# Going back to ScalarE's logarithm table only where the list needs it next

## The diff under test

After a gelu the table of the logarithm is loaded if, going round the list, a step that uses it comes before the next gelu. Before, it was loaded if the next step was anything but a gelu. Steps that are in neither group (`oa`, `nmt`, `sq...`, `qhi`, `khi`) are skipped in the search.

```diff
+NORM_STEPS = ("exp", "lnn", "lnz", "ln1", "ln2", "rsn", "rsz", "rs1", "rs2", "lnd", "rd")
...
+                def next_table(steps, i):
+
+                    for k in range(1, len(steps) + 1):
+                        step = steps[(i + k) % len(steps)][1][0]
+                        if step in ("gea", "geb"):
+                            return "gelu"
+                        if step in NORM_STEPS:
+                            return "norm"
+
...
                             evacs(act.activation(gl[p][:, j, :], ps[:, 0:N], ACT.Gelu, bias=bias_s[:, l2, 3 + j:4 + j]),
                                   at, r, d, p)
-                            if steps[(i + 1) % len(steps)][1][0] not in ("gea", "geb"):
+                            if next_table(steps, i) == "norm":
                                 act.preload_act_table_set(NORM_SET)
```

## The computation

```python
for i in range(DEPTH):
    y = layernorm(h, ln1_w[i], ln1_b[i])
    qkv = (y @ qkv_w[i] + qkv_b[i]).reshape(B, NTOK, 3, HEADS, hd)
    qkv = qkv.transpose(2, 0, 3, 1, 4)
    q, k, v = (qkv[0], qkv[1], qkv[2])
    attn = jax.nn.softmax(jnp.einsum('bhnd,bhmd->bhnm', q, k) * scale, axis=-1)
    o = jnp.einsum('bhnm,bhmd->bhnd', attn, v)
    o = o.transpose(0, 2, 1, 3).reshape(B, NTOK, DIM)
    h = h + (o @ proj_w[i] + proj_b[i])
    y = layernorm(h, ln2_w[i], ln2_b[i])
    y = jax.nn.gelu(y @ fc1_w[i] + fc1_b[i], approximate=False)
    h = h + (y @ fc2_w[i] + fc2_b[i])
```

## Baseline

| | |
|---|---|
| time, median of 3 (lowest to highest) | 6567.05 us (6566.55 to 6569.7) |
| the profiled execution | 6608.32 us, span 6606.5 us |
| TensorE busy | 5751.7 us, 87% |
| ScalarE busy | 5035.9 us, 76% |
| VectorE busy | 4263.2 us, 65% |
| granted TensorE clock, mean | 0.93 |

### Profiler output for the unedited kernel

How to read it: one execution, slowest core, us unless ns; L and a number is a source line. 1 busy time by engine, 2 the same in 40 slices (tenths; PEclk the granted TensorE clock), 3 DMA queues, 4 the chain that set the end, 5 groups by cost and what they waited for, 6 DMA issues and landing times. The chain is left out here.

```text
span 6606.5 us, 133765 instructions
## 1 busy us (share of the span) xinstructions
PE 5751.7 (87%) x42444; PEld 3280.2 (50%) x42444; DVE 4263.2 (65%) x8477; ACT 5035.9 (76%) x8291; POOL 841.9 (13%) x931
## 2 busy tenths in 40 slices
PE   4898899899889898898988888988988888979877
PEld 2444444444445444444444444444444444447676
DVE  6666767666766656666767566666666676734466
ACT  3787878787878878787979687878878787845544
POOL 1000000000000000000000000000000000004567
PEclk8999999999999989999999999999999998989889
DMA  1323232322222232323232232223232323244276
GB/s 56 89 61 90 64 89 62 86 64 69 80 74 77 66 79 63 91 65 85 65 88 63 67 83 74 74 64 88 61 89 61 91 64 84 65 99 115 83 211 180
DMA packets 548811, 541.40 MB, mean 82 GB/s; under 512 B 53932, under 2 KB 518183, under 8 KB 538854
## 3 DMA queue, kind: packets, MB, share of 16 engines
q1 hardware_dynamic: 533700, 505.64, 29.0%
q0 software_dynamic: 13088, 26.26, 1.1%
q10 hardware_dynamic: 1302, 0.29, 0.0%
HBM read 370.52 MB, written 160.81 MB: 80 GB/s over the span
## 5 line engine op out<-in xcount | busy, mean ns | idle before, releaser
L1091 DVE TENSOR_REDUCE nmax<-psA 69x4 f16<-69x788 f32 (+1 forms) x2058 | 1984.7, 972 | 772.1 <-PE psA L816 723.2
L960 ACT ACTIVATE prob<-psA 69x788 f32<-69x788 f32 (+1 forms) x2064 | 1651.0, 820 | 459.6 <-PE psA L829 340.9
L829 PE MATMUL psA<-qst,kst 65*128 65x197 f16 (+1 forms) x8256 | 1053.6, 258 | 168.5 <-DMA kst<-qk_dram 55.9
L1049 POOL TENSOR_TENSOR keo<-ksp,half_s 128x394 f16<-128x394 f16 x512 | 421.1, 844 | 5275.9 <-ACT ksp L996 5275.9
L829 PEld LDWEIGHTS psA<-qst,kst 65*128 65x128 f16 (+1 forms) x8256 | 712.6, 108 | 678.8 <-issue 366.4
L848 PE MATMUL psO<-prob,vals 128*32 128x197 f32 (+1 forms) x16512 | 927.5, 343 | 12.8 <-ACT prob L960 1.9
L816 PE MATMUL psA<-keo,qsp 32*128 32x394 f16 (+1 forms) x4112 | 684.7, 348 | 100.9 <-DVE nmax L1091 48.1
L858 PE MATMUL psD<-gl,fc_s 128*128 128x394 f32 x1040 | 491.2, 602 | 215.3 <-ACT gl L1021 215.2
L816 PEld LDWEIGHTS psA<-keo,qsp 32*128 32x128 f16 (+1 forms) x4112 | 205.4, 98 | 935.0 <-issue 616.8
L848 PEld LDWEIGHTS psO<-prob,vals 128*32 128x32 f32 (+1 forms) x16512 | 440.8, 111 | 319.3 <-issue 171.0
L858 PE MATMUL psD<-sq,mean_s 128*128 128x394 f32 x1302 | 580.9, 529 | 10.8 <-ACT sq L935 10.7
(11 more groups left out here) (201 smaller groups left out, 7349.8 us busy)
## 6 DMA issues: line engine op xcount, KB each, us to landing
qst<-qk_dram SPq DMA_DIRECT2D x514, 197.0 KB, 3.5
kst<-qk_dram SPq DMA_DIRECT2D x1028, 98.5 KB, 3.3
patches<-x SPq DMA_DIRECT2D x66, 1176.0 KB, 7.0
qk_dram<-ksp SPq DMA_DIRECT2D x256, 197.0 KB, 2.6
qk_dram<-qsp SPq DMA_DIRECT2D x256, 197.0 KB, 3.1
wpk<-wp SPq DMA_DIRECT2D x106, 321.0 KB
xin<-xs_dram SPq DMA_DIRECT2D x106, 132.0 KB
ho_dram<-ho SPq DMA_DIRECT2D x68, 197.0 KB, 3.8
```

The source lines that it names most:

```text
L829: last = pe.matmul(psA[0:tn, m, j // 2, (j % 2) * TOK:(j % 2 + 1) * TOK], kst[s][p][0:ONE_ROW + 1, 4 * g + j, b * TOK + t0:b * TOK + t0 + tn],
L960: act.activation(prob[0:tn, n % 4, :, :].rearrange("p (a c) n -> p a c n", c=2), psA[0:tn, slot_of(at, r, ("c", p, n)), :, 0:2 * TOK].rear ...
L1049: last = pool.tensor_tensor(keo[p][:, :, e, :], ksp[p][:, 0, :].rearrange("p (b t) -> p b t", b=IMG), half_s[:, e:e + 1].unsqueeze(2).to_b ...
L1091: dve.tensor_reduce(nmax[p][0:tn, b, t, 4 * g:4 * g + 4].rearrange("p (a c) -> p a c", c=2), psA[0:tn, slot_of(at, r, ("b", p, n)), :, 0:2 ...
```

## Measured

Run time went down by 3.8%.

The changed kernel takes 6308.43 us (median of 4; 6302.44 to 6336.75) against 6566.8 us (median of 4): a ratio of 0.9616, 95% interval 0.9586 to 0.9647, so 232 to 272 us less, 258 us by the medians. The profiled execution of the kernel before was 41 us above its median, so the two spans differ by more (294.6 us) than the times do.

What follows compares the result with a forecast made beforehand. It took TensorE, busiest at 87%, to be held at round ends by fc2's wait for ScalarE's second gelu; 2.8 us at 96 ends and 1 us at 16 gave 269 + 16 = 285 us, so 6282 us, range 6195 to 6375.

Steps and rivals of the forecast that it cites:

- What is removed: Between the two gelus of a round end, the middle two of four loads go: 2.57 us at 96 ends, about 1.28 at 16.
- What a load costs: On ScalarE around the two gelus at a round end, each table load takes 1.28 us.
- That all of it lies on the path: At round ends all 2.57 us count, as fc2's 99 waits for gelu total 215.2 us, 2.2 us each.
- The slow products behind the wait: On TensorE after fc2's wait, fc2 takes 2.39 us against 1.52, v 1.92 against 1.07: some 1.7 us an end.
- The sum: Over all round ends, 2.8 us at 96 and 1 us at 16: 269 + 16 = 285 us gained.
- two brakes: Against the gain at round ends: the DMA bringing nmT back, and VectorE's share of the chain to the projection; neither sized separately.
- The way to the other side: After gelu a, Identity forces its own load, four loads stay: 6567 us or some 5 above; same 0.05, slower 0.02.

## Review

### Why the prediction was right, and where its sum was off

**Main cause.** At 96 round ends two table loads of 1.28 us went from between the two gelus, and the second gelu (gelu b) and everything behind it in ScalarE's list came forward. Two chains start there and meet at the first score products of the round: gelu b to fc2 (the second product of the hidden layer) and v (the values) on TensorE, and gelu b to the copy of the negated maxima (nmT) and the DMA that brings it back. Both had to come forward. With the loads put back behind the second gelu, so that only gelu b and fc2 stayed early (v then waited for nmT's PSUM bank), the kernel took 6785.58 us; with all loads of the kernel before but nmT ahead of the second gelu, so that only the nmT chain was early, it took 6591.25 us against 6572.97 us. With both early it takes 6308.43 us. From the first load of a round's end to the score products it was 10.10 us and became 7.98 us, and a regular round fell from 38.87 to 36.45 us (means of 79 rounds in each trace).

**What is removed.** The prediction counted 2.57 us at 96 ends and 1.28 us at 16 wraps of the loop, where the gelu's load stays. The trace has 112 loads fewer back to the logarithm's table and 97 fewer of the gelu's. This was right, the one in the last part aside. It rested on the copy of the heads, an Identity, needing no table of its own; it ran between the gelus with no load in front. The Trainium skill's "ScalarE: Activation LUTs", section "Table sets: the hidden batching unit", says that cheap functions such as copy and identity are in every set; the trace agrees.

**What a load costs.** The prediction priced a load at the 1.28 us that it is busy. In the trace of the kernel before a load starts 0.02 us behind the instruction ahead of it, and the next one starts 0.01 us behind the load. The page "ScalarE: Activation LUTs" of the Trainium skill, section "What ACT_TABLE_LOAD costs", adds a drain of about 1.38 us and comes to 2.66 us for every switch. The trace does not agree, and it decides: the first gelu ends at 3116.99, the load runs from 3117.01, and the next instruction starts at 3118.30, 1.3 us for the switch.

**That all of it lies on the path.** The prediction held that all 2.57 us were on the path, and put the price on fc2's 99 waits for the gelu, 215.2 us. These waits went (2.3 us are left), but they were not what cost by themselves: with fc2 early and only nmT late the kernel was no faster (6785.58 us). That 215.2 us is near the gain of 258 us is in part luck: the wait (2.18 us an end) and what the chain through nmT came forward (2.05 us) are nearly equal here. Nor did all of it reach the path: without the loads, the copy of the heads waits 0.52 us for its products on TensorE, so 2.05 of the 2.57 us reach nmT. One needless load of 1.28 us put there cost 98.5 us in all, 0.88 us an end, where a pace set by ScalarE's total of work would have cost 143 us.

**The slow products behind the wait, the step that failed.** The prediction added some 1.7 us an end for fc2 and v running slow, and took 2.8 us an end after its deductions. The slowness was real at the end that it read: the granted clock was 0.58 over the 3.87 us of fc2 and v, and 1.00 over the whole round afterwards. But it was not there at every end: at 24 of the 96 ends of the kernel before, fc2 and v took their usual 1.59 and 1.12 us behind the same wait. And where it was, it ran beside the chain through nmT: the score products began 2.13 us behind nmT with the slowness and 2.06 us without it, in the same kernel, and 2.07 us behind it after the change. The regular rounds of the kernel before took 38.50 us where the products were not slow and 38.82 us where they were (medians of 23 and 56 rounds; the means are 38.51 and 39.01). So the slowness was worth 0.3 to 0.5 us an end where it stood, not 1.7 us. The rounds without it became 2.06 us shorter, from 38.51 to 36.45, which is what nmT came forward.

**The sum.** The prediction took 2.8 us at 96 ends and 1 us at the 16 wraps of the loop, 285 us; the kernel gained 258 us. In the two traces, which differ by more than the medians (294.6 us), a regular round gave back 2.42 us on average, 194 us in all. The round that starts at a wrap gave back 0.35 us and not 1: fc2 had no wait there to lose. The third round of an iteration gave back 3.8 us and the second 2.2 us, which the sum did not have; why they gained more is open. That the total came so near is partly these differences cancelling.

**What stood against it.** The prediction named two brakes: the DMA that brings nmT back, and VectorE's share of the chain to the projection. The first was one: TensorE's waits for it rose from 43.9 to 96.9 us, with 24.0 us for nmT's PSUM bank. The second does not show: TensorE waited 14.6 us for VectorE ahead of the projection before and 14.2 us after. What holds nmT back is the load that still stands ahead of it, though it is a Copy and needs neither table. With nmT moved ahead of that load the kernel took 6187.16 us, 121 us less, and the wait for its DMA was 0.3 us.

**The way to the other side** (Identity forcing a load of its own) did not happen: the copy runs between the gelus with no load ahead of it, and 209 loads are gone.

### What to carry to other kernels

A table load that is put in "as soon as the next step is something else" is paid by every step behind it, also by those that need neither table: look for the next step that really needs the other table, and let the copies that start transfers go first (121 us here, from moving one copy ahead of a load). Before adding up the waits on the engine that waits, follow every chain from the instruction that moves to where they meet: if two tie, moving one alone can bring nothing, as with fc2 alone (6785.58 us) and nmT alone (6591.25 us) here, and a slowness that runs beside the other chain is little extra gain (0.3 to 0.5 of 1.7 us here).

### What the runs showed that was not expected

Two loads cost differently in two places. Between the gelus TensorE idled 2.18 us ahead of fc2, and the slow stretch behind it, at 0.58 of the clock, fell on fc2 and v, beside nmT's DMA; at 24 of the 96 ends no slow stretch followed. Put back behind the second gelu, the loads made it idle 2.88 us ahead of v, and the slow stretch, 6.74 us at 0.51, fell on v, the score products, the projection and the moments. From the score products to the later ones it was then 5.19 us against 3.10 us, and the round took 40.98 us against 36.45 us without the loads, 4.53 us for 2.57 us of loads. The idle times of 0.30 and 0.80 us in the changed kernel were followed by no fall of the granted clock.
